# A four-layer image kernel: constant rows cleared by GpSimd, the first head's preparation reordered, later maximum visits, layer 1 weights loaded in the last head

**Profiler page.** The page is one execution under the profiler, slowest core; times in us unless marked ns, Lnnn a source line. Parts: engine busy times, 40 slices in busy tenths (PEclk is TensorE's granted clock), DMA queues, the critical chain, the costliest instruction groups (busy, mean ns, idle before and its releaser), DMA issues.

```text
span 3118.8 us, 65914 instructions
## 1 busy us (share of the span) xinstructions
PE 2946.5 (94%) x27966; PEld 1605.1 (51%) x27966; DVE 2200.9 (71%) x2696; ACT 1599.8 (51%) x2743; POOL 1766.7 (57%) x838
## 2 busy tenths in 40 slices
PE   4899999999999999999999999999999969999994
PEld 3455555565555555555555555555555534555454
DVE  6688888868777778578888886777777544424554
ACT  2556666656665666366656665666555513121241
POOL 0477777757777777367777776767777720000000
PEclk9999999999999999999999999999999989999997
DMA  3000000000000000000000000000000040000002
GB/s 122 1 1 1 1 1 1 1 1 1 1 1 1 1 1 1 1 1 1 1 1 1 1 1 1 1 1 1 1 1 1 1 70 1 2 2 12 0 1 108
DMA packets 6643, 28.04 MB, mean 9 GB/s; under 512 B 864, under 2 KB 2272, under 8 KB 4320
## 3 DMA queue, kind: packets, MB, share of 16 engines
q1 hardware_dynamic: 6368, 24.00, 2.6%
HBM read 15.61 MB, written 8.39 MB: 8 GB/s over the span
## 4 chain that ended last, share of the span: by engine, by line
PE 82%; ACT 6%; POOL 5%; DVE 4%; issue 3%; POOLq 0%; ACTq 0%; DVEq 0%
PE pvo L1550 25%; PE st L1540 25%; PE mx L1519 8%; POOL arena L583 4%; PE misc L1507 3%; PE mx L1653 3%; ACT arena L662 3%; ACT arena L617 2%; PE mx L1817 1%; PE st L1653 1%; DVE arena L910 1%; PE mx L1778 1%; PE st L1672 1%; PE mx L1672 1%; PE st L1569 1%
## 5 line engine op out<-in xcount | busy, mean ns | idle before, releaser
L662 ACT ACTIVATE arena<-st 128x512 f32<-128x512 f32 x2048 | 1213.4, 596 | 895.8 <-PE st L1540 877.3
L583 POOL TENSOR_TENSOR arena<-arena 128x1024 f32<-128x1024 f32 x640 | 1510.7, 2360 | 89.7 <-ACT arena L662 47.2
L910 DVE TENSOR_REDUCE arena<-mx 128x1 f32<-128x1024 f32 x1024 | 1201.7, 1215 | 274.1 <-PE mx L1519 265.5
L1550 PE MATMUL pvo<-arena 128*64 128x256 f32 x8192 | 1285.6, 385 | 1.5 <-ACT arena L662 1.4
L1540 PE MATMUL st<-arena 128*64 128x512 bf16 x8192 | 1276.7, 380 | 9.3 <-ACT arena L662 4.1
L1550 PEld LDWEIGHTS pvo<-arena 128*64 128x64 f32 x8192 | 597.9, 136 | 406.2 <-issue 132.7
L1540 PEld LDWEIGHTS st<-arena 128*64 128x64 bf16 x8192 | 502.7, 110 | 380.0 <-ACT arena L662 70.9
L579 POOL TENSOR_TENSOR arena<-arena 128x1024 f32<-128x1024 f32 x64 | 151.1, 2361 | 649.8 <-ACT arena L662 649.8
L1519 PE MATMUL mx<-arena 64*64 64x512 bf16 x4096 | 333.2, 391 | 22.3 <-DVE arena L910 22.3
L598 POOL IOTA arena<- 128x256 f32 x1 | 0.3, 344 | 368.4 <-DVE X L1228 368.4
L1519 PEld LDWEIGHTS mx<-arena 64*64 64x64 bf16 x4096 | 80.1, 104 | 249.3 <-issue 177.7
(11 more groups left out here) (274 smaller groups left out, 2004.5 us busy)
## 6 DMA issues: line engine op xcount, KB each, us to landing
X<-in_x SPq DMA_DIRECT2D x8, 1024.0 KB, 12.7
out<-X SPq DMA_DIRECT2D x8, 1024.0 KB, 9.2
arena<-in_rel_table SPq DMA_DIRECT2D x8, 364.5 KB, 16.0
arena<-in_w_qkv_t SPq DMA_DIRECT2D x1, 768.0 KB, 12.0
arena<-in_w_t SPq DMA_DIRECT2D x2, 288.0 KB, 4.2
arena<-in_w_t SPq DMA_DIRECT2D x1, 384.0 KB, 3.3
arena<-in_w_t SPq DMA_DIRECT2D x2, 192.0 KB, 4.3
arena<-in_w_proj_t SPq DMA_DIRECT2D x1, 256.0 KB, 12.2
```

The lines of the kernel that those rows point to most:

```text
L583: pool.tensor_tensor(acc_pool[:, :, :], acc_pool[:, :, :], prob[:, j % NBUF, :, :], ALU.add).then_inc(pool_sums, 1)
L662: act.activation(prob[:, j % NBUF, c % 2, :], st[:, c % 2, :], ACT.Exp, scale=SCALE0).then_inc(exp_done, 1)
L910: dve.tensor_reduce(part_max[:, u % SUBS, u // SUBS:u // SUBS + 1], mx_of(g, u)[:, :, :].rearrange("p r n -> p (r n)"), AX.X, ALU.max).the ...
L1550: last = pe.matmul(pvo[half * DH:(half + 1) * DH, 0:QB], v_sb[:, c, h * DH:(h + 1) * DH], prob[:, j % NBUF, c % 2, half * QB:(half + 1) * QB],
```

**Old kernel.**

| what | value |
|---|---|
| median of 3 runs | 3122.86 us (3122.43 to 3123.66) |
| profiled execution: time, span | 3120.5 us, 3118.8 us |
| busy: TensorE, VectorE, GpSimd, ScalarE | 2946.5, 2200.9, 1766.7, 1599.8 us |
| transfers: issue to landing, w_qkv and w_proj | 12.0 and 12.2 us |
| TensorE busy from 1118 to 1154 us (one step) | 35.92 of 36 us |
| TensorE busy, granted clock, DMA share, 2523 to 2535 us | 0.00 us, 0.59, 1.05 |
| the same, 2543.4 to 2551.4 us | 0.00 us, 0.63, 1.05 |
| ScalarE's eight fills of the layer 1 image | from 2525.46 us, 5.75 us |

**Computes.**

```python
def _L0_conv_ref(x, gn_scale, gn_bias, w_qkv, b_qkv, w_proj, b_proj):
    ...
    xn = xn * gn_scale[None, :, None] + gn_bias[None, :, None]
    qkv = jnp.einsum('oc,bct->bot', w_qkv, xn) + b_qkv[None, :, None]
    q, k, v = jnp.split(qkv.reshape(b * NH, 3 * ch, t), 3, axis=1)
    w = jax.nn.softmax(jnp.einsum('bct,bcs->bts', q * scale, k * scale), axis=-1)
    a = jnp.einsum('bts,bcs->bct', w, v).reshape(b, c, t)
    return xf + jnp.einsum('oc,bct->bot', w_proj, a) + b_proj[None, :, None]

def _L1_conv_ref(x, bn1_g, bn1_b, qkv_dw, qkv_pw, ...):
    h = _batchnorm(x, bn1_g, bn1_b)
    qkv = _dw_sep_conv(h, qkv_dw, qkv_pw)
    ...
```

**Change tried.**

- GpSimd instead of VectorE clears the constant rows of q_lm and k_h1 and sets the rows of ones; ScalarE waits for them ahead of the first row of maxima.
- In the first head's preparation the query and key biases come first, the value and output biases behind the first and second block of queries; the blocks go through two PSUM banks instead of four, and the units of maxima through both buffers instead of one; VectorE takes the low parts ahead of the units.
- The last three visits of a step come one chunk later.
- The weights of layer 1 are loaded during the last head's steps, into room that the even heads' keys leave (the key tiles are split by the parity of the head for that); five of the eight pieces of the table wait for blocks of layer 1's queries.
- GpSimd builds the diagonals when the last sums of layer 0 are used, no longer after the end of layer 0.

```diff
-VISITS = {2: 0, 6: 1, 10: 2, 13: 3, 14: 4, 18: 5, 21: 6, 24: 7}
+VISITS = {2: 0, 6: 1, 10: 2, 13: 3, 14: 4, 19: 5, 22: 6, 25: 7}
...
@@ -170,9 +171,11 @@
 
         O = early([P, KT, HW])
         q_hh = early([P, RING * TB], BF16)
-        k_hl = early([P, 2, HW], BF16)
         q_lm = early([P, RING * TB], BF16)
-        k_h1 = early([P, 2, HW], BF16)
+        k_odd = [early([P, HW], BF16) for _ in range(2)]
+        early([P, 8])
+        k_even = [early([P, HW], BF16) for _ in range(2)]
+        k_hl, k_h1 = [[k_even[n], k_odd[n]] for n in range(2)]
...
@@ -474,17 +475,18 @@
                     sp.dma_start(wproj[:, :, :], w_proj_t.rearrange("(k p) o -> p k o", p=P)).then_inc(weights_loaded, 16)
 
             def load_weights():
+                n = 0
                 for dst, src in ((w1, w1_t), (w_out, w_out_t)):
                     for half in range(2):
                         for k in range(KT):
+                            sp.wait_ge(exp_done, exps((HEADS - 1) * NTB + n // 2, n % 2 * NPAIR))
+                            n += 1
                             turn = (half * KT + k) * QR
                             sp.dma_start(dst[turn:P, half, k, :], src[k * P:(k + 1) * P - turn, :])\
                                 .then_inc(weights1_loaded, 16)
                             if turn:
                                 sp.dma_start(dst[0:turn, half, k, :], src[(k + 1) * P - turn:(k + 1) * P, :])\
                                     .then_inc(weights1_loaded, 16)
-                sp.dma_start(k_gb[:, :, :], k_norm).then_inc(weights1_loaded, 16)
-
...
             def load_table():
 
+                sp.dma_start(k_gb[:, :, :], k_norm).then_inc(weights1_loaded, 16)
                 for r in range(P // RS):
+                    if r >= TABLE_FIRST:
+                        sp.wait_ge(q_ready, (r - TABLE_FIRST) * KT + 1)
                     first = rel_table[:, r * TABLE:r * TABLE + BIAS_RUN]
                     src = bass.AP(first.tensor, first.offset, [[1, RS], [TABLE * TABLE, HEADS1], [1, BIAS_RUN]])
                     sp.dma_start(table[r * RS:(r + 1) * RS, :, 0:BIAS_RUN], src).then_inc(table_loaded, 16)
 
+            load_weights()
             sp.wait_ge(layer0_done, B)
-            load_weights()
             load_table()
             load_late_weights()
             store_out()
...
-            def later_constants():
+            def constant_rows():
+                pool.wait_ge(consts_ready, CONSTS)
+                for n, rows in enumerate((k_h1[0], k_h1[1], q_lm)):
+                    pool.memset(rows[DH:P, :], 0.0).then_inc(pool_chain, 1)
+                    pool.wait_ge(pool_chain, chain + n + 1)
+                for n in range(2):
+                    for i, row in enumerate((DH, DH + LO_ROW)):
+                        pool.memset(k_h1[n][row:row + 1, :], 1.0).then_inc(rows_ready, 1)
+                        pool.wait_ge(rows_ready, 2 * n + i + 1)
+
+            def diagonals():
 
                 pool.wait_ge(consts_ready, CONSTS)
...
+            def later_constants():
                 row0 = (NTB - 1) * TILE_HEADS
+            constant_rows()
             pool.sem_inc(pool_sums, POOL_PAIRS)
             pool.sem_inc(pool_total_ready, 1)
             with pool.Fori(0, B * NH * NTB) as g:
                 sums(g)
 
+            pool.wait_ge(o_copied, HEADS * NTB + 1)
+            pool.wait_ge(total_ready, HEADS * NTB)
+            diagonals()
             pool.wait_ge(layer0_done, B)
             for edge in (0, PAD - 1):
...
                 def prepare_first():
-                    act.wait_ge(bv_ready, 1)
+                    act.wait_ge(bqk_ready, 1)
                     for i in range(NTB + V_LAG):
                         if i < NTB:
                             for part in range(PARTS):
-                                high_part(0, i, first_bank[i % 4], part)
+                                high_part(0, i, bank[i % 2], part)
                         if i >= V_LAG:
                             copy_values(0, i - V_LAG, pvo[:, :])
...
                 prepare_first()
+                act.wait_ge(rows_ready, 4)
                 max_row(0)
...
-                dve.memset(q_lm[DH:P, :], 0.0)
-                dve.memset(max_cols[:, :, :], 0.0)
-                link(dve.memset(k_h1[DH:P, :, :], 0.0))
-                dve.memset(k_h1[DH:DH + 1, :, :], 1.0)
-                link(dve.memset(k_h1[DH + LO_ROW:DH + LO_ROW + 1, :, :], 1.0))
+                link(dve.memset(max_cols[:, :, :], 0.0))
                 dve.wait_ge(ident_ready, 1)
                 dve.tensor_copy(ident_bf[:, :], ident[:, :]).then_inc(consts_ready, 1)
...
                 def biases(b):
-                    dve.wait_ge(bias_ready, b + 1)
-                    link(dve.tensor_tensor(b_qk[:, b, :], misc[:, 8:8 + NH], col("b_qk", 0, NH), ALU.add))
+                    qk_biases(b)
+                    v_biases(b)
+
+                def qk_biases(b):
+                    dve.wait_ge(bias_ready, 2 * b + 1)
+                    dve.tensor_tensor(b_qk[:, b, :], misc[:, 8:8 + NH], col("b_qk", 0, NH), ALU.add).then_inc(bqk_ready, 1)
+                    dve.wait_ge(bqk_ready, b + 1)
+
+                def v_biases(b):
+                    dve.wait_ge(bias_ready, 2 * b + 2)
                     dve.tensor_tensor(b_v[:, :], misc[:, 16:16 + KT], col("b_v", 0, KT), ALU.add).then_inc(bv_ready, 1)
...
                 def prepare_first():
                     head_weights(0)
+                    qk_biases(0)
                     value_weights(0)
                     for i in range(NTB + LAG + 1):
+                        if i < NTB:
+                            low_parts(0, i, bank[i % 2])
+                        if i == 0:
+                            v_biases(0)
+                        if i == 1:
+                            out_bias(0)
                         for u in first_units(i):
                             unit_max(0, u)
-                        if i < NTB:
-                            low_parts(0, i, first_bank[i % 4])
                     row_max(0)
                     head_weights(1)
 
                 def unit_max(g, u):
                     dve.wait_ge(mx_ready, g * UNITS + (u + 1))
                     dve.tensor_reduce(part_max[:, u % SUBS, u // SUBS:u // SUBS + 1],
-                                      mx_of(g, u)[:, :, :].rearrange("p r n -> p (r n)"), AX.X, ALU.max).then_inc(mx_free, 1)
+                                      mx[u % 2][:, :, :].rearrange("p r n -> p (r n)"), AX.X, ALU.max).then_inc(mx_free, 1)
...
                 dve.wait_ge(weights_loaded, 16 * 3)
-                for stage in range(5):
+                for stage in range(3):
                     group_norm(0, stage)
                 prepare_first()
...
                 def biases(b):
+                    qk_biases(b)
+                    v_biases(b)
+
+                def qk_biases(b):
 
                     pe.wait_ge(affine_ready, b + 1)
                     for h in range(NH):
                         for k in range(KT):
-                            pe.matmul(misc[:, 8 + h:9 + h], wqkv[:, k, h * 2 * DH:(h + 1) * 2 * DH], gn[:, 6, k:k + 1],
-                                      start=(k == 0), stop=(k == KT - 1))
+                            last = pe.matmul(misc[:, 8 + h:9 + h], wqkv[:, k, h * 2 * DH:(h + 1) * 2 * DH],
+                                             gn[:, 6, k:k + 1], start=(k == 0), stop=(k == KT - 1))
+                    last.then_inc(bias_ready, 1)
+
+                def v_biases(b):
                     for m in range(KT):
                         for k in range(KT):
                             last = pe.matmul(misc[:, 16 + m:17 + m], wqkv[:, k, V_COL + m * P:V_COL + (m + 1) * P],
...
                 def prepare_first():
 
+                    qk_biases(0)
                     pe.wait_ge(head_w_ready, 1)
                     for i in range(NTB + LAG + 1):
-                        makes_v = V_LAG <= i < NTB + V_LAG
-                        units = first_units(i)
-                        if units:
-                            parts_done(min(i - 1, NTB))
-                            unit(0, units[0])
                         if i < NTB:
-                            if i >= 4:
-                                pe.wait_ge(lo_done, (i - 3) * 2)
+                            if i >= 2:
+                                pe.wait_ge(lo_done, (i - 1) * 2)
                             for k in range(KT):
-                                last = pe.matmul(first_bank[i % 4], w_head[:, k, 0:2 * DH],
+                                last = pe.matmul(bank[i % 2], w_head[:, k, 0:2 * DH],
                                                  X[:, 0, k, i * TB:(i + 1) * TB], start=(k == 0), stop=(k == KT - 1))
                             last.then_inc(qk_ready, 1)
-                        if makes_v:
+                        if i == 0:
+                            pe.wait_ge(bqk_ready, 1)
+                            v_biases(0)
```

(29 more changed lines are left out.)

**Outcome.** Faster: a run takes 1.5% less time than it did.

The changed kernel takes 3076.66 us (median of 4 runs, 3075.97 to 3078.96) where the kernel before took 3123.06 us: ratio 0.9853, 95% interval 0.9841 to 0.9865, 46.4 us less. The profiled execution has a span of 3074.3 us where it was 3118.8 us.

| stretch | before, us | after, us | difference |
|---|---|---|---|
| start to TensorE's query and key biases | 39.6 | 32.4 | -7.2 |
| to the first scores (first head's preparation) | 64.0 | 50.4 | -13.6 |
| to the last turn of maxima (the steps) | 2353.0 | 2346.3 | -6.7 |
| to the last projected block (end of layer 0) | 64.2 | 64.3 | +0.1 |
| to layer 1's first convolution | 14.4 | 9.5 | -4.9 |

The account below looks back on a forecast made before the run. Prediction: VectorE's clears bound the start, alternating TensorE and VectorE the first head's preparation, TensorE (busy 35.92 of 36 us) a steady step. Savings 10 + 9.5 + 5 + 14 = 38.5 us gave 3084 us, range 3064 to 3102.

Parts of the forecast that it names:

- The start: Kernel start: most of VectorE's clears move to idle GpSimd; some 10 us go if X and weights land by about 16 us.
- The preparation: First head's preparation: both maxima buffers and value and output biases no longer ahead of the first queries save 9.5 us.
- The steps: Steady steps: the visit at chunk 21 waits 0.25 us; 0.1 us a step should go, 5 us over some 55 steps.
- The start of the convolution: Before layer 1: diagonals made during the last projection leave five of eight image fills (5.75 us) as gate, 6 us less.
- The stall in the convolution: Layer 1's convolution: TensorE's 8.05 us wait under weight and table transfers; weights early, five table pieces later give 8 us back.
- The strongest other side: Steps: later visits add one 0.9 us wait to each of 55, 50 us, about 3134 us; chance of slower 0.04.

**Why the prediction came out right in the time, and in which terms it missed.**

The forecast was 3084 us in a range of 3064 to 3102 us; the change measured 3076.66 us against 3123.06 us before. The main causes are two. In the first head's preparation the second maxima buffer, together with the new order, freed TensorE from waiting for each reduction, and the first queries no longer waited for the value and output biases: 64.0 to 50.4 us. In the first convolution of layer 1 TensorE no longer stood waiting for its instructions behind bulk transfers: 52.7 to 40.0 us. These are 26.3 of the 44.5 us of span; earlier statistics, later visits and early diagonals give 7.2, 6.7 and 4.9 us.

- **The start was put at 10 us and gave 7.2.** The reason was right: VectorE's clears were the path, and behind them the landing of x and the weights (16.21 us) is the floor. With the clears back on VectorE the kernel took 3085.55 us, 8.9 us more. What the step left out is that GpSimd's clears reach past the statistics: a two-column copy of VectorE waited until a single-row clear ended at 28.88 us and took 2.27 us instead of 0.17. The Trainium skill, "SBUF — State Buffer", section "SBUF: two separate sides", says that VectorE and GpSimd share a pair of ports, which one of them holds for a whole instruction while the other waits, and that VectorE takes it in a two-port mode or, against a GpSimd instruction that reads SBUF, with two inputs from SBUF. This trace agrees with such a wait for the copy (2.27 us, ending with the clear) and shows none for the statistics (678 ns each); the mode of either stands in no row here.
- **The preparation was put at 9.5 us and gave 13.6.** The mechanism was right, the term too small. From the query and key biases to the first query matmul it took 8.4 us and takes 3.6 (4.8 us less); from there to the last block of queries 35.9 and 30.2 us (5.7 less, a steady block taking 4.25 us, not the forecast 4.5); from there to the first scores 19.8 and 16.8 us (3.0 less). The parts that the prediction named (3.6 us of biases, 0.70 us in each of eight units, 1.37 us in a block) make more than 9.5 us, and how they made 9.5 it does not say. With one maxima buffer put back, and nothing else, this stretch took 69.4 us, more than before the change, and the kernel 3094.54 us. So the new order without the second buffer is a loss: it puts the low parts ahead of the reductions, which only a second buffer can bear. The moved biases were not put back by themselves.
- **The steps were put at 5 us and gave 6.7.** The visit at chunk 21 waited for a reduction and took 0.70 us instead of 0.56; a step fell by 0.13 us, not 0.1. With the earlier visits put back the steps took 8.0 us more.
- **The start of the convolution was put at 6 us and gave 4.9.** With the diagonals back after layer 0 it started 14.9 us after layer 0's end, with them early 9.5 us. The prediction took ScalarE's fills as the gate and left out GpSimd's selections, which now follow at once where the diagonals used to stand. Beside one of them a two-column operation of VectorE, on which all fills wait, took 0.88 us instead of 0.17, most of the missing 1.1 us; beside the next two, VectorE's eight fills took 5.25 us instead of 3.78 and became the gate. With the diagonals back after layer 0 no selection ran beside them, and they took 0.16 and 3.81 us.
- **The stall in the convolution was put at 8 us and gave 12.7.** The cause that the prediction could only suppose, from a wait for nothing shown under a full DMA share, is shown: in the first 8.4 us of the convolution before, no packet of instructions arrived, and the stall of 8.05 us ended 3.4 us after one had begun; after, two arrived in the first 8.4 us. Either half of the old transfers brings the stall back: with the weights loaded after layer 0 it lasted 3.88 us and the convolution took 47.1 us, with the table loaded at once 7.80 us and 50.8 us. What was left out is what follows a stall. The windows before (us, then busy us of PE, PEld, DVE, ACT, POOL, granted clock, DMA share, GB/s):

```profile
2535.00:2543.40 8.40, 8.21 (x193) 4.30 (x194) 3.31 (x5) 0.00 (x0) 6.26 (x11) 0.78 1.06 115
2543.40:2551.40 8.00, 0.00 (x0) 0.00 (x0) 0.00 (x0) 0.00 (x0) 0.00 (x0) 0.63 1.05 119
2551.40:2562.00 10.60, 8.80 (x207) 4.55 (x218) 1.29 (x2) 1.08 (x2) 0.00 (x0) 0.79 0.48 53
```

and after, from the convolution's start:

```profile
2502.90:2511.40 8.50, 8.50 (x217) 5.09 (x230) 4.89 (x15) 1.70 (x3) 0.00 (x0) 0.77 0.28 32
2511.40:2520.00 8.60, 8.60 (x291) 7.09 (x271) 1.29 (x2) 1.20 (x2) 0.00 (x0) 1.00 0.01 4
```

TensorE, idle through the stall, came back at the lower clock, 1.2 GHz: the granted clock was 0.50 from 2551.4 to 2555.0 us, a mean of 0.79 over the 10.6 us, with a second stall of 1.77 us in them. Both kernels start the convolution at that clock; after the change TensorE leaves it once, and the granted clock is 1.00 from 2507 us on. So of the 12.7 us 9.8 are the two stalls, and the other 2.9 are put down to the clock behind the first. The Trainium skill, "Runtime: NRT & Kernel Launch", section "Instruction fetch mechanics", says that an engine fetches its program in blocks of 16 KiB through a DMA queue of its own, and calls the cost mostly hidden. The trace agrees on the queue and the size (one packet, 0.02 MB); under bulk transfers it was not hidden here.

- **The strongest other side**, that the later visits add a wait of 0.9 us to each step, did not come: the steps got shorter.

By terms the forecast was short by 4.1, 1.7 and 4.7 us (preparation, steps, convolution) and long by 2.8 and 1.1 us (start, start of the convolution): 6.6 us of the 7.3 us by which it was too high. Part of the nearness is luck, since 3.9 us of error in one direction hid as much in the other. What is left is less than the measured differences between runs.

**What to carry to other kernels.**

"issue" on TensorE in unrolled code, under a full DMA share, is to be read with the packets of the instruction queue: if none arrives until the stall ends, move or pace the bulk transfers, and count the low clock behind the stall with it. A second buffer and an order of work belong together: here the order without the buffer lost 5.4 us, and with it gained 13.6. Work handed to an idle GpSimd is free only where VectorE's instructions beside it do not wait for it; look at the short ones (0.17 to 2.27 us and 0.17 to 0.88 us here), not only at the long.

**What the runs showed of the hardware that was not expected.**

- A VectorE copy of 128x2 waited 2.1 us for a GpSimd clear of one row of 4096 bf16 (3.5 us each), while VectorE's statistics and aggregation beside such clears took what they took without them (678 and 344 ns). Beside GpSimd's selections an operation of VectorE on 128x2 with two inputs took 0.88 us instead of 0.17, and two fills of 128x512 took 2.52 us, where all eight take 3.78 us without selections. A single-row clear of 4096 bf16 takes 3.5 us on GpSimd and 3.47 us on VectorE, as much as one of 64 rows on GpSimd (3.5 us).
- TensorE ran on for 8.2 to 8.4 us of its convolution without one block of new instructions, in three kernels alike, and then stood for 3.88 to 8.05 us, until 3.1 to 3.4 us after the next packet of instructions had begun.
- Stretches with the same instructions differ from run to run: 50.4 to 52.5 us in the preparation, 531.2 to 534.5 us behind the first convolution.
